# The preparation before audio cross-attention moved into the projections, and the output weights moved into the last audio batch

### Which function is being tuned?

```python
b, nq, _ = x.shape                       # 16, 64, 256; context 16 x 1601 x 256; 16 heads of 64
q = _heads(x @ Wq)                       # x is layer-normed
k, v = _heads(ctx_t @ Wk), _heads(ctx_t @ Wv)
sim = einsum('bihd,bjhd->bhij', q, k) * SCALE + einsum('bihd,ijd->bhij', q, rel_k[dist]) * SCALE
attn = softmax(sim)
out = einsum('bhij,bjhd->bihd', attn, v) + einsum('bhij,ijd->bihd', attn, rel_v[dist])
def stream(W_k, W_v, ctx):
    kh, vh = _heads(ctx @ W_k), _heads(ctx @ W_v)
    a = softmax(einsum('bihd,bjhd->bhij', q, kh) * SCALE)
    return einsum('bhij,bjhd->bihd', a, vh)
out = out + stream(Wk_ip, Wv_ip, ctx_i) * (tanh(alpha) + 1.0)
out = out + stream(Wk_ap, Wv_ap, ctx_a) * (tanh(beta) + 1.0)
x = x + out.reshape(b, nq, 1024) @ Wo + bo
# then x += self_attention(layernorm(x)) with w_attn, and x += experts(layernorm(x))
```

### What does the change do?

`prepare` is gone as a block. Its work, and the first batch's context splits, turns and folds, stand in `project`: the audio context is loaded after the fourth weight; the splits and transposes of the context are put between the first six value chunks, the turns and splits of `Wk_ap` between the next ones, then the split of `Wv_ap`, and the eight folds stand at the end. Buffers are shared for that (`Front`, `v_out` in the memory of `Wk_ip` and `xnT`). `OT` is zeroed at the head of `cross_attention` on GpSimd. `Wo`, `w_attn` and `bo` are loaded in the last audio batch into the context's memory and split there in seven pieces, one per head pair; `OT` is split in eighths.

```diff
@@ project, sync
-        for n, name in enumerate(names):
+        for n, name in enumerate(loads):
             if n >= 2:
                 sp.wait_ge(w_lo, n - 1)
             sp.dma_start(staged[n % 2][:, :, :], weight_rows(a[name])).then_inc(w_loaded[name], 16)
...
+            if n == 4:
+                sp.wait_ge(job_lo, Q)
+                context.load_first(sp)
...
+        sp.wait_ge(q_stored, 32)
+        for b in range(2):
+            queries.load(sp, b)
...
             sp.wait_ge(job_lo, V + 2 * c + 2)
             sp.dma_start(scr["v"][row:row + n, :], v_out[c % VB][0:n, :, :].rearrange("p s n -> p (s n)")).then_inc(v_stored[c % VB], 16)
             row += n
+            if c == 0:
+                sp.wait_ge(front.pad_zeroed, 2)
+            if c < NPREP:
+                sp.wait_ge(front.csplit_lo, c + 1)
+                for s in range(2):
+                    sp.dma_start_transpose(front.ctxT[s][:, 2 * c:2 * c + 2, :, :].rearrange("d c k j -> d (c k) j"),
+                                           front.ctx_s[s][:, 2 * c:2 * c + 2, :].rearrange("j c d -> j (c d)")).then_inc(front.ctxt_loaded[c // 2], 16)
@@ project, tensor, in the loop over value chunks and behind it
+            g = c - NPREP
+            if g in range(PAIRS // 2):
...
+                for u in range(2):
+                    for k in range(KD):
+                        mm = pe.transpose(bank[:, 1 + g % 2, (2 * u + k) * P:(2 * u + k + 1) * P],
+                                          staged[1][:, k, (2 * g + u) * P:(2 * g + u + 1) * P], ident[:, :])
+                mm.then_inc(wk_turned, 1)
+
+        pe.wait_ge(queries.ready, 4)
+        pe.wait_ge(wk_lo, PAIRS // 2)
+        for p in range(PAIRS):
+            if p >= len(FOLD_BANKS):
+                pe.wait_ge(front.fold_lo, p + 1 - len(FOLD_BANKS))
+            for k in range(KD):
+                mm = mm3(pe, bank[:, FOLD_BANKS[p % 3], k * P:(k + 1) * P], [w[:, p, k * P:(k + 1) * P] for w in audio.wkT],
+                         [q[:, p, :] for q in queries.tiles[0]])
+            mm.then_inc(front.fold_ready, 1)
@@ project, scalar, in the loop over value chunks (vector makes the low parts likewise)
+            if c == 0:
+                act.wait_ge(context.loaded, 32)
+                act.wait_ge(q_stored, 32)
+                act.wait_ge(front.pad_zeroed, 2)
+            if c < NPREP:
+                for ps, cs in ctx_chunks(c):
+                    ins = split_hi(act, front.ctx_s[0][ps, cs, :], context.nat[ps, cs, :], SA)
+                ins.then_inc(front.csplit_hi, 1)
+            elif g in range(PAIRS // 2):
+                act.wait_ge(wk_turned, g + 1)
+                src, dst = wk_job(g)
+                split_hi(act, dst[0], src, SW).then_inc(wk_hi, 1)
+            elif g == PAIRS // 2:
+                act.wait_ge(w_loaded["Wv_ap"], 16)
+                split_hi_in_place(act, audio.wv[0][:, :, :], staged[0][:, :, :], SW, (w_scaled, 6)).then_inc(w_hi, 1)
...
@@ cross_attention, last batch
+                if p == 0 and not left:
+                    sp.wait_ge(csplit_lo, B * NPREP)
+                    late.load(sp, a)
...
+                if p and not left:
+                    if p == 1:
+                        act.wait_ge(u_ready, LAST - PAIRS)
+                    late.scalar(act, p - 1)
...
+                if p > 1 and not left:
+                    late.vector(dve, p - 2)
@@ cross_output
-        weights.load(sp, a)
-        self_weights.load(sp, a)
...
-        weights.scalar(act)
-        for h in range(4):
-            c = slice(h * QUARTER, (h + 1) * QUARTER)
+        for h in range(8):
+            c = slice(h * EIGHTH, (h + 1) * EIGHTH)
             split_hi(act, O[0][:, :, c], OT[:, :, c], SA).then_inc(o_hi, 1)
-        self_weights.scalar(act)
...
-        pe.wait_ge(weights.wo_lo, 1)
         for t in range(TT):
-            pe.wait_ge(o_lo, t // 2 + 1)
+            pe.wait_ge(o_lo, t + 1)
@@ perceiver_layer
-                phase(prepare, a, scr, OT, audio, rel, queries, context.load_first, ident)
```

More of the change, by code:

```diff
@@ new lines, with __init__, zero, load @@
+class RelativeTables:
+    def __init__(self, m):
+        self.kT = [m.sb(f"relkT_{n}", [P, NREL], F16) for n in "hl"]
+        self.far = m.sb("far", [P, 2, TXT])
+class QueryDiagonals:
+    def __init__(self, m, q):
+        self.tiles = [[m.sb(f"q_diag_{n}{i}", [P, PAIRS, P], F16) for n in "hl"] for i in range(2)]
+        self.rows = m.sb("q_rows", [P, 2, 2, PAIRS, NQ], F16)
+        self.q = q
+        self.zeroed = m.sem("q_diag_zeroed")
+        self.loaded = m.sem("q_rows_loaded")
+        self.ready = m.sem("q_diag_ready")
+    def zero(self, pool):
+        for parity in range(2):
+            for s in range(2):
+                pool.memset(self.tiles[parity][s][:, :, :], 0.0).then_inc(self.zeroed, 1)
+    def load(self, sp, b):
+        for s in range(2):
+            sp.dma_start(self.rows[:, b % 2, s, :, :].rearrange("p m q -> p (m q)"), self.q[s, b]).then_inc(self.loaded, 16)
+    def block(self, b, s, e):
+        h = slice(e * HD, (e + 1) * HD)
+        return self.tiles[b % 2][s][h, :, h], self.rows[h, b % 2, s, :, :]
@@ new lines, with __init__ @@
+class Front:
+    def __init__(self, m):
+        C, F = NCH * D, KD * PAIRS * P
+        whole = m.sb("front", [P, 2 * B * PAIRS * NQ], F16)
+        self.qT = [whole[:, s * B * PAIRS * NQ:(s + 1) * B * PAIRS * NQ].rearrange("p (b m q) -> p b m q", b=B, m=PAIRS) for s in range(2)]
+        self.ctx_s = [whole[:, s * C:(s + 1) * C].rearrange("p (c d) -> p c d", c=NCH) for s in range(2)]
+        self.ctxT = [whole[:, (2 + s) * C:(3 + s) * C].rearrange("p (c k j) -> p c k j", c=NCH, k=KD) for s in range(2)]
+        self.qf = [whole[:, 4 * C + s * F:4 * C + (s + 1) * F].rearrange("p (k m q) -> p k m q", k=KD, m=PAIRS) for s in range(2)]
+        self.late_wo = [t.rearrange("p c k j -> p (c k j)")[:, 0:PAIRS * D].rearrange("p (m n) -> p m n", m=PAIRS) for t in self.ctxT]
+        self.late_attn = [t.rearrange("p c d -> p (c d)")[:, 0:KD * 3 * D].rearrange("p (k n) -> p k n", k=KD) for t in self.ctx_s]
+        self.pad_zeroed = m.sem("ctx_pad_zeroed")
+        self.fold_ready, self.fold_hi, self.fold_lo = m.sem("fold_ready"), m.sem("fold_hi"), m.sem("fold_lo")
+        self.ctxt_loaded = [m.sem(f"ctxT_loaded{n}") for n in range(SB)]
+        self.csplit_hi, self.csplit_lo = m.sem("csplit_hi"), m.sem("csplit_lo")
@@ L144, in project, with by_k, ctx_chunks @@
+def by_k(bank):
+    return bank[:, 0:KD * P].rearrange("p (k q) -> p k q", k=KD)
+def ctx_chunks(j):
+    if 2 * j + 2 < NCH:
+        return [(slice(0, P), slice(2 * j, 2 * j + 2))]
+    return [(slice(0, P), slice(2 * j, 2 * j + 1)), (slice(0, TAIL), slice(2 * j + 1, 2 * j + 2))]
+def project(nc, m, a, scr, x, ident, audio, rel, queries, context, front):
+    qT = front.qT
     xn = m.sb("xn_a", [P, TT, D])
     xnT = [m.sb(f"xnT_a{s}", [P, KD, T], F16) for s in "hl"]
-    ctx_ti = m.sb("ctx_ti", [TI, B, D])
+    ctx_ti = context.nat[0:TI, :, :]
@@ L150, in project @@
     names = ["Wq", "Wk", "Wk_ip", "Wv", "Wv_ip"]
-    W = {n: [m.sb(f"{n}_{s}", [P, KD, INNER], F16) for s in "hl"] for n in names}
+    W = {n: [m.sb(f"{n}_{s}", [P, KD, INNER], F16) for s in "hl"] for n in names[2:]}
+    W["Wq"] = [w[:, :, :].rearrange("p m d -> p (m d)").rearrange("p (k n) -> p k n", k=KD) for w in audio.wkT]
+    W["Wk"] = audio.wv
+    loads = names + ["Wk_ap", "Wv_ap"]
     VB = 4
     KT = m.sb("KT", [P, B, 2, PAIRS, TI], F16)
-    v_out = [m.sb(f"v_out{i}", [P, 2, INNER], F16) for i in range(VB)]
+    v_out = W["Wk_ip"] + [t[:, :, :] for t in xnT]
+    k_rows = m.sb("relk_rows", [NREL, 2, HD])
+    v_rows = m.sb("relv_rows", [NREL, HD])
+    v_heads = m.sb("relv_heads", [NREL, 2, INNER], F16)
+    far_e = [m.sb(f"far{e}", [P, 2, TXT]) for e in range(2)]
+    zeros = m.sb("zeros", [P, 4 * PAD])
     bank = m.ps("bank_a", [P, 8, 512])
@@ L160, in project @@
     ctx_loaded = m.sem("ctx_ti_loaded")
-    w_loaded = {n: m.sem(f"{n}_loaded") for n in names}
+    w_loaded = {n: m.sem(f"{n}_loaded") for n in loads}
     w_hi = m.sem("w_hi")
@@ L191, in _ @@
                     sp.dma_start(ctx_ti[rows, :, :], a["ctx"][:, rows, :].rearrange("b j d -> j b d")).then_inc(ctx_loaded, 16)
+            if n == 1:
+                for c in range(2):
+                    sp.dma_start(k_rows[:, c, :], a["rel_k"]).then_inc(k_loaded, 16)
+                sp.dma_start(v_rows[:, :], a["rel_v"]).then_inc(v_loaded, 16)
+                for c, ab in enumerate(("alpha", "beta")):
+                    sp.dma_start(audio.gains[:, c:c + 1], a[ab].rearrange("(a b) -> a b", a=1).broadcast_to([P, 1])).then_inc(ab_loaded, 16)
+                sp.wait_ge(zeros_made, 1)
+                for slot in range(4):
+                    sp.dma_start(scr["skew_p"][slot], zeros[:, :]).then_inc(pads_stored, 16)
+            if n == 4:
+                sp.wait_ge(job_lo, Q)
+                context.load_first(sp)
         sp.wait_ge(job_hi, K)
```

(104 more changed lines are left out.)

287 lines of the change are left out of this document (93 added, 194 removed).

### What did one profiled run look like?

How to read it: one execution, slowest core, us unless ns; L and a number is a source line. 1 busy time by engine, 2 the same in 40 slices (tenths; PEclk the granted TensorE clock), 3 DMA queues, 4 the chain that set the end, 5 groups by cost and what they waited for, 6 DMA issues and landing times. The chain is left out here.

```text
span 1703.3 us, 32952 instructions
## 1 busy us (share of the span) xinstructions
PE 1583.2 (93%) x13085; PEld 1114.7 (65%) x13085; DVE 1048.2 (62%) x2378; ACT 823.9 (48%) x1378; POOL 682.3 (40%) x613
## 2 busy tenths in 40 slices
PE   6955999999999999999999999999999479799997
PEld 3623777777777777777777777777777355544543
DVE  5543566565666656566665666666565457746886
ACT  7532545555555555555554555555444413344332
POOL 3121445353454535444453545445354417100222
PEclk9976999999999999999999999999999789897999
DMA  6875778787878879789887888978876300201110
GB/s 184 221 277 131 147 156 166 153 186 137 171 157 150 169 158 184 140 161 165 152 162 158 179 143 158 171 146 181 143 143 114 90 13 2 76 1 35 40 38 25
DMA packets 569114, 229.22 MB, mean 135 GB/s; under 512 B 516307, under 2 KB 555423, under 8 KB 566913
## 3 DMA queue, kind: packets, MB, share of 16 engines
q1 hardware_dynamic: 568961, 227.12, 64.7%
HBM read 68.63 MB, written 32.58 MB: 59 GB/s over the span
## 5 line engine op out<-in xcount | busy, mean ns | idle before, releaser
L813 POOL TENSOR_TENSOR prob_l<-prob,prob_h 128x768 f16<-128x768 f32 (+1 forms) x256 | 409.0, 1618 | 644.4 <-ACT prob_h L1040 644.4
L52 PE MATMUL U_bank<-ctx_h,probT_h 128*128 128x256 f16 (+1 forms) x1536 | 419.0, 273 | 0.2 <-DMA probT_l<-prob_l 0.2
L54 PE MATMUL U_bank<-ctx_h,probT_l 128*128 128x256 f16 (+1 forms) x1536 | 418.5, 272 | 0.0
L53 PE MATMUL U_bank<-ctx_l,probT_h 128*128 128x256 f16 (+1 forms) x1536 | 418.4, 272 | 0.0
L1109 DVE TENSOR_REDUCE maxes<-S 128x1 f32<-128x512 f32 (+1 forms) x384 | 261.6, 681 | 207.4 <-PE S L54 206.9
L1032 ACT ACTIVATE prob<-S,negmax 128x1508 f32<-128x1508 f32 x128 | 193.9, 1515 | 309.8 <-DVE negmax L1114 309.8
L52 PE MATMUL S<-ctxT_h,q_fold_h 128*128 128x512 f16 (+2 forms) x1024 | 323.0, 325 | 14.1 <-DMA ctxT_l<-ctx_l 8.4
L53 PE MATMUL S<-ctxT_l,q_fold_h 128*128 128x512 f16 (+2 forms) x1024 | 332.3, 325 | 0.0
L54 PE MATMUL S<-ctxT_h,q_fold_l 128*128 128x512 f16 (+2 forms) x1024 | 313.4, 325 | 0.0
L1040 ACT ACTIVATE prob_h<-prob 128x768 f16<-128x768 f32 (+1 forms) x256 | 198.4, 829 | 0.3
L54 PEld LDWEIGHTS U_bank<-ctx_h,probT_l 128*128 128x128 f16 (+1 forms) x1536 | 150.1, 98 | 17.7
(11 more groups left out here) (357 smaller groups left out, 3085.8 us busy)
## 6 DMA issues: line engine op xcount, KB each, us to landing
ctx_nat<-in_ctx SPq DMA_DIRECT2D x16, 1408.0 KB
skew_score_scratch<-rel_ext SPq DMA_DIRECT2D x32, 280.0 KB, 3.6
expert_f<-in_w SPq DMA_DIRECT2D x24, 256.0 KB, 3.3
kt_scratch<-KT SPq DMA_DIRECT2D x4, 1488.0 KB, 12.9
KT_b<-kt_scratch SPq DMA_DIRECT2D x16, 372.0 KB, 3.3
v_scratch<-v_out SPq DMA_DIRECT2D x11, 512.0 KB, 5.0
V_b<-v_scratch SPq DMA_DIRECT2D x16, 308.0 KB
rel_q<-skew_score_scratch SPq DMA_DIRECT2D x64, 77.0 KB, 2.6
```

The lines of the kernel that those rows point to most:

```text
L52: pe.matmul(out, lh, rh, start=first, stop=False)
L53: pe.matmul(out, lh, rl, start=False, stop=False)
L54: return pe.matmul(out, ll, rh, start=False, stop=last)
L813: pool.tensor_tensor(lo[:, c], prob[:, c], hi[:, c], ALU.subtract).then_inc(psplit_lo, 1)
```

### What were the times without the change?

| | before |
|---|---|
| median of three runs | 1703.7 us (1702.91 to 1707.85) |
| the profiled execution, its time | 1705.01 us |
| its span in the trace | 1703.3 us |
| PE / DVE / ACT / POOL busy | 93% / 62% / 48% / 40% of the span |
| granted TensorE clock, mean | 0.961 of full |
| DMA engines busy for the hardware queue | 64.7% |

### What happened to the run time?

Run time went down by 1.6%.

The changed kernel takes 1677.9 us (median of three runs, 1674.94 to 1678.15) against 1703.7 us: a ratio of 0.9837 with a 95% interval of 0.9807 to 0.9867, so 26 us or 1.6% less. The profiled execution took 1678.15 us with a span of 1676.4 us; the mean granted clock of TensorE is 0.973 (0.961 before). The forecast was 1665 us, with 1653 to 1679 us as its range. The time lies inside, at the upper end: the gain was forecast at 38.5 us and is 26.

The account below looks back on a forecast made before the run. The prediction took TensorE to bound the steady state, which the change leaves alone. Gains of 25 us at the front and 13.5 us at the end gave 1703.7 - 25 - 13.5 = 1665 us, range 1653 to 1679.

Parts of the forecast that it names:

- two stretches in which TensorE stood idle: Before the first scores (107.35 to 151.05 us), TensorE busy 13.9 of 42.5 us; before the first output matmul, idle 18.24 us.
- the value loop was taken to grow by 6 us: Projections: twelve transposes (16 us) and audio loads share the stretch with value stores; estimated stretch 6 us.
- 25 us from the front: Between projections and audio stage: about 31 us to be had, 6 us given back, leaving a gain of 25 us.
- 14.5 us to the end of the scores alone: After the last value chunk: folds with splits 7 us, block change 1.5, one pair's scores 6, ending near 122 us.
- The end: 13.5 us forecast: Output block: matmuls start sooner, gaining 14.5 us; late pieces cost about 1 us; 13.5 us enters the sum.
- The late pieces: Last audio batch: seven small split pieces on ScalarE and VectorE, claimed to cost about 1 us.
- the start of the output product: Head of the output block: matmuls start some 3 us after the last audio work instead of 18.24.
- 2.5 us for the whole eighth: Before the first output matmul: an eighth of the split claimed to need about 2.5 us.
- The strongest way to the other side: Value loop grows 45 us from queue hold-ups; total 1704 to 1706 us; chances 0.02 within 0.3%, 0.03 slower.

### Why was the prediction right in direction and mechanism, and half as large again as the gain?

**What was forecast right.** The forecast was that the change removes two stretches in which TensorE stood idle, one between the projections and the audio stage and one at the head of the output block, and leaves the steady state alone. That is the main cause of the measured 26 us (1.6%, ratio 0.9837): the first softmax exponent starts at 139.48 instead of 154.76 us, and TensorE waits 7.40 instead of 18.24 us before the output product. With only the front part of the change the kernel took 0.9921 of the time before, and the output block was 41.7 us long again instead of 30.1: the front is worth some 13 us, the end some 11 in the block's length (12.8 between the two profiled spans).

**The step that failed: the value loop was taken to grow by 6 us.** I expected 25 us from the front; 15.3 came at the first exponent. From the last value split to the first exponent the changed kernel needs 10.3 us, less than I had allowed (14.5 us to the end of the scores alone). But the last value split itself ends at 129.21 us where it ended at 108.04, 21.2 us later and not 6: the loop starts 2.9 us later, and it takes 51.5 us instead of 33.2, 18.3 more. I had put the 6 us on the twelve transposes and the loads. The transposes were not the main part: with the queue's order mended, moving them all behind the loop took some 3 us off it from its fifth chunk on, by one trace, while the first exponent came 11.2 us later. What the loop lost to were mainly two orders.

- *The order of the issuing queue.* The load of `Wv_ap` waits for a split on GpSimd and stands before the store of the queries; the query rows wait for the queries to land and stand before the stores of the keys. So the first key store went out at 71.86 instead of 59.30 us, the first value store at 86.04 instead of 77.50 us, and ScalarE waited 12.66 instead of 6.29 us for the first buffer. With the same transfers in another order the key stores went out at 59.86 us, the wait was 7.22 us, the first exponent came 5.9 us earlier (some 2 us of it because the loop happened to start earlier) and the time was 0.9788 of the kernel before.
- *The order on ScalarE and VectorE.* A split of `Wv_ap` that nobody needs before the first projection of the audio result, and that of the relative values, were put in front of the last value chunk and the folds. Moved behind the fourth chunk, into the wait for the first buffer, they fit into idle time (7.72 us of that wait were left): the last value split ended at 122.56 instead of 129.21 us, the first exponent came 5.6 us earlier, and the time was 0.977 of the kernel before.

With these two mended together (and the addition of `bo` held back) the value loop took 39.8 us, 6.6 more than in the kernel before and close to the 6 of the forecast, so the two orders are what the 6 us left out. The first exponent came at 127.59 us, where the forecast gain of 25 us amounts to 129.8. That this fits too is partly luck: the loop still started 3.7 us later than in the kernel before, and the 9.2 us that followed it were less than allowed for.

These are readings of single traces. The changed front was traced three times in all, twice with changes that act only later, and its first exponent started at 139.48, 141.11 and 143.65 us, with TensorE's clock between the last value split and that exponent granted 0.83, 0.63 and 0.61. The gains of 5.6 and 5.9 us stand against the earliest of the three; the times, of four executions each, have the same sign.

**The end: 13.5 us forecast.** The length of the output block fell by 11.4 us. The late pieces cost the last batch 0.4 us, and I had allowed 1. The term that was mis-sized is the start of the output product, put at 3 us behind the last audio work, and in it the first low part of `OT`: I took 2.5 us for the whole eighth, and the low part alone took 4.51 us, the other seven 1.21 us each. It runs beside the GpSimd addition of `bo` to `x` (1332.73 to 1337.25 us) and ends at 1338.33, 1.1 us behind it, about as if it had begun when the addition ended. With that addition held back until the low parts were written, all eight took 1.22 us, TensorE waited 4.11 instead of 7.40 us, and the block was 3.1 us shorter. The low part of the relative values shows the same: 1.22 us in the kernel before, 4.31 us beside the GpSimd split of `Wv_ap` (122.88 to 126.94 us), ending 1.1 us behind it. So does the output block of the kernel before, where it could have been seen: the first of its four low parts of `OT` took 5.91 us beside the GpSimd subtraction for `Wo` (1356.41 to 1360.49 us), the other three 2.28 us each. The Trainium skill, page "SBUF — State Buffer", section "Who interferes with whom", states that a VectorE instruction with two SBUF inputs contends with a GpSimd instruction that reads SBUF, and that whoever issues first holds the port pair they share for its whole instruction while the other is fully blocked. By that rule both low parts of the changed kernel, each issued about 1 us behind the GpSimd instruction, must wait for its end, and the traces agree: both end 1.1 us behind it, about their own duration.

**What was given back on the way.** The lead of 15.3 us at the first exponent is 13.0 us at the last text addition. About 0.4 us of that are the late pieces. About 1.6 us are lost with the late pieces taken out as well, and what differs there is TensorE's clock: in the ten microseconds from the last exponent on it was granted 0.83 in both, against 1.00 in the kernel before. Over the whole stretch from the last exponent to the last text addition the length follows the grant in all eight traces: 20.3 us at 1.00, 21.9 to 22.5 us at 0.92, 23.5 us at 0.85. TensorE has gaps there in all (7.0 of 10 us busy in the kernel before, 6.8 in the changed one, 7.3 with the front alone). Why the grant fell in all seven kernels with the new front and not in the one trace of the kernel before is open; no run isolates it. Another 2.5 us of the span appear only behind the norm, in code that the change doesn't touch. That stretch took 314.1 to 318.0 us in the eight traces, so these 2.5 us can't be put down to the change.

**The strongest way to the other side** was a value loop longer by 45 us, from stores, loads and transposes holding each other up. The mechanism was there, more in the order of issue than in the bytes, and with the splits put in front of the last chunk it made the loop 18.3 us longer, a good deal less than the 45 us that would have undone the change.

### What carries over to other kernels?

When work is moved into a stage that looks idle, look at the in-order lists before counting bytes: the queue that issues the transfers, and the program of each engine. A wait put into such a list holds back all that stands behind it, and work that nobody needs soon belongs into a wait that exists, not in front of the last step of the stage. And price an element-wise instruction with two SBUF inputs by what GpSimd does beside it, not by its duration elsewhere.

### What did the runs show of the hardware?

- A store can hold the issuing queue much longer than the 0.3 us of its shortest issue: in the changed kernel the four key stores of 1488 KB took 0.4 to 6.5 us each, 11.6 us together, and the value store behind them 7.74 us, while the DMA engines were 80% busy or more (72.4 to 94 us). What comes next in that queue waits, whatever it is.
- Twelve transposes cost 1.3 us of issue each when nothing else was in the queue (16.05 us together); between value stores of the changed kernel a pair took 2.7 to 3.5 us, so the stores beside them made them little dearer.
- The same VectorE instruction on the same shapes took 1.2 us alone and 4.3 to 4.5 us beside a GpSimd subtraction or addition of 128x2048 elements.
- With the same instructions, the stretch from the last value split to the first exponent took 10.3 us with TensorE granted 0.83, and 12.1 and 12.6 us at 0.63 and 0.61.
